# Two-element graph attention, 8 cores: the second element's second softmax layer without attention transposes

### What is the reference?

```python
def layer(h, params):                      # l = 0, 1, for each element
    u = jnp.einsum('bid,bjd->bij', h, h) / temper
    a = jax.nn.softmax(u, axis=-1)
    delta = a * adjacency_matrix
    attn = delta / (jnp.sum(delta, axis=-1, keepdims=True) + 1e-10)
    hl = h @ wl.T + b_l
    hs = h @ ws.T + b_s
    hr = h @ wr.T + b_r
    diag_a = jnp.diagonal(attn, axis1=1, axis2=2)
    ctx = (attn * upper) @ hl + diag_a[..., None] * hs + (attn * lower) @ hr
    o = (ctx - mean) / jnp.sqrt(var + LN_EPS) * g + beta
    return jax.nn.relu(o)
...
h = jnp.maximum(_layernorm(x, axis=-1), 0.0)
x = x + _L0_gnn_ref(h, adj, ...)           # the residual after l = 1
h = jnp.maximum(_layernorm(x, axis=-1), 0.0)
x = x + _L1_gnn_ref(h, adj, ...)           # l = 2, 3
```

### What does the change do?

(1, 1) joins `COLUMN_MAX`, so its D section has no transposes and its F section has the job "B". In layers of that form the four diagonals of maxima are made by ScalarE and no longer by VectorE. Of the first element's four residual tiles, VectorE adds 0 and 1 at step 3 of F(1, 1), and tiles 2 and 3 are taken through the relu by ScalarE and added by GpSimd. The statistics of the first element's next input move one step later in F(1, 1), their root on GpSimd and offset on VectorE with them, and ScalarE normalises behind the third attention block in H(1, 1).

```diff
-COLUMN_MAX = ((0, 1),)
+COLUMN_MAX = ((0, 1), (1, 1))
+
+POOL_ADDS = ((0, 1, 2), (0, 1, 3))
...
             def softmax_exp(b, l, t):
                 if (b, l) in COLUMN_MAX:
                     act.wait_ge(nmax_done.sem, nmax_done.at((b, l, t)))
+                    if t == 0 and max_row_done.index[(b, l, 0)]:
+                        act.wait_ge(full["B"].sem, max_row_done.index[(b, l, 0)])
+                    act.activation(max_diag[:, t * P:(t + 1) * P], ident[:, :], ACT.Copy,
+                                   scale=negmax[:, t:t + 1].bitcast(F32)).then_inc(max_diag_done.sem, 1)
                     act.activation(e[:, t, :], source_of("U", b, l, t)[:, :], ACT.Exp, bias=vecs["nmax"][:, b, l, t:t + 1],
...
+            def relu_out(b, l, t):
+                act.wait_ge(affine_done.sem, affine_done.at((b, l, t)))
+                act.activation(hs[:, t, :], hs[:, t, :], ACT.Relu).then_inc(relu_out_done.sem, 1)
...
                             value_hi(b, l, i)
+                        if ("F", b, l) in RESIDUAL_IN and NT <= i <= NT + 1:
+                            relu_out(*RESIDUAL_IN[("F", b, l)], i - NT + 2)
...
-                if s == "H" and soft and ("F", b, l) in STATS_IN:
-                    normalise_x(STATS_IN[("F", b, l)])
                 if s == "H" and (b, l) in COLUMN_MAX:
                     for t in range(2, NT + 1):
                         plain_att_hi(b, l, t)
+                        if t == 2 and ("F", b, l) in STATS_IN:
+                            normalise_x(STATS_IN[("F", b, l)])
...
-                    dve.wait_ge(resid_done.sem, resid_done.at((b, 1, t)))
+                    added = pool_added if (b, 1, t) in POOL_ADDS else resid_done
+                    dve.wait_ge(added.sem, added.at((b, 1, t)))
                 dve.bn_stats(xstats[:, t, :], xs[b][:, t, :]).then_inc(xstats_done.sem, 1)
...
-                    dve.tensor_scalar(max_diag[:, t * P:(t + 1) * P], ident[:, :], negmax[:, t:t + 1].bitcast(F32), None,
-                                      ALU.mult).then_inc(max_diag_done.sem, 1)
...
-                        if guest and 1 <= i <= NT:
-                            residual(*guest, i - 1)
+                        if guest and i == NT - 1:
+                            residual(*guest, 0)
+                            residual(*guest, 1)
                         if beside is not None:
-                            for t in {NT: (0, 1), NT + 1: (2, 3)}.get(i, ()):
+                            for t in {NT + 1: (0, 1), NT + 2: (2, 3)}.get(i, ()) if late else {NT: (0, 1), NT + 1: (2, 3)}.get(i, ()):
                                 stats_x(beside, 1, t)
-                            if i == NT + 1:
+                            if i == (NT + 2 if late else NT + 1):
                                 aggregate_x(beside, 1, TILES)
...
-                        if beside is not None and i == 2 * NT - 1:
+                        if beside is not None and i == 2 * NT - 1 and not late:
                             offset_x(beside, 1, TILES)
                         if late and i > NT:
                             diagonal_parts(b, l, i - NT - 1)
+                        if late and beside is not None and i == 2 * NT - 1:
+                            offset_x(beside, 1, TILES)
...
+                    if (b, l) == (1, 1):
+                        dve.wait_ge(pool_added.sem, pool_added.at(POOL_ADDS[-1]))
...
-                    pool.wait_ge(full["D"].sem, full["D"].at((1, 1, NT)))
+                    pool.wait_ge(full["U"].sem, full["U"].at((1, 1, NT - 1)))
...
+                    for t in TILES:
+                        if (*guest, t) in POOL_ADDS:
+                            pool.wait_ge(relu_out_done.sem, relu_out_done.at((*guest, t)))
+                            pool.tensor_tensor(xs[guest[0]][:, t, :], hs[:, t, :], xs[guest[0]][:, t, :],
+                                               ALU.add).then_inc(pool_added.sem, 1)
...
-                        if i == 2 * NT - 2 and beside is not None:
+                        if i == (NT - 1 if (b, l) in COLUMN_MAX else 2 * NT - 2) and beside is not None:
                             root_x(beside, 1, TILES)
```

More of the change, by code:

```diff
@@ L330, in program @@
         affine_done = signal("affine_done", [(b, l, t) for b, l in ends for t in TILES if (b, l, t) not in direct])
-        resid_done = signal("resid_done", [(b, l, t) for b, l in ends for t in TILES if (b, l, t) not in direct])
+        resid_done = signal("resid_done", [(b, l, t) for b, l in ends for t in TILES if (b, l, t) not in direct and (b, l, t) not in POOL_ADDS])
+        relu_out_done = signal("relu_out_done", POOL_ADDS)
+        pool_added = signal("pool_added", POOL_ADDS)
         xstats_done = signal("xstats_done", X_TILES)
```

### What does the profiler show before the change?

The page is one execution under the profiler, slowest core; times in us unless marked ns, Lnnn a source line. Parts: engine busy times, 40 slices in busy tenths (PEclk is TensorE's granted clock), DMA queues, the critical chain, the costliest instruction groups (busy, mean ns, idle before and its releaser), DMA issues.

```text
span 323.2 us, 4975 instructions; the slowest of 8 cores (322.3 to 323.2 us)
## 1 busy us (share of the span) xinstructions
PE 312.6 (97%) x1812; PEld 298.9 (92%) x1812; DVE 229.7 (71%) x613; ACT 145.0 (45%) x268; POOL 144.3 (45%) x161
## 2 busy tenths in 40 slices
PE   7999999999999999999999999999999999999990
PEld 5899999999998999999989999899998999889990
DVE  5799793885869986999978865445464464568676
ACT  2665306537186724738052480523925246152520
POOL 3562111108400362937524562605893077173745
PEclk9999999999999999999999999999999999999998
DMA  6999720000640011002313000000000000002002
GB/s 189 310 244 301 237 73 0 2 0 3 153 66 2 0 22 56 0 2 63 77 35 43 8 0 0 2 0 0 2 17 9 2 0 2 0 1 99 0 0 97
DMA packets 11111, 17.09 MB, mean 53 GB/s; under 512 B 848, under 2 KB 9040, under 8 KB 11088
## 3 DMA queue, kind: packets, MB, share of 16 engines
q1 hardware_dynamic: 10656, 16.20, 18.6%
q10 hardware_dynamic: 432, 0.59, 0.6%
HBM read 15.21 MB, written 1.57 MB: 52 GB/s over the span
## 4 chain that ended last, share of the span: by engine, by line
PE 92%; DVE 3%; DMA 2%; POOL 1%; ACT 1%; issue 0%; DVEq 0%; SPq 0%; POOLq 0%
PE bank L478 78%; PE bank L580 2%; PE bank L519 2%; PE bank L518 2%; PE bank L507 2%; DMA x<-in_x 2%; PE bank L545 1%; PE bank L649 1%; DVE bank L950 1%; PE bank L676 0%; PE bank L678 0%; PE bank L677 0%; PE bank L489 0%; PE bank L485 0%; PE bank L486 0%
## 5 line engine op out<-in xcount | busy, mean ns | idle before, releaser
L478 PE MATMUL bank<-whi,hThi 128*128 128x384 f32 x192 | 65.1, 339 | 0.3 <-DVE vlo L878 0.3
L478 PE MATMUL bank<-whi,hTlo 128*128 128x384 f32 x192 | 64.5, 336 | 0.0
L478 PE MATMUL bank<-wlo,hThi 128*128 128x384 f32 x192 | 64.5, 336 | 0.0
L1305 POOL TENSOR_TENSOR wlo<-wraw,whi 128x1152 fp32r<-128x1152 f32 x12 | 32.0, 2678 | 20.7 <-ACT whi L705 20.7
L478 PEld LDWEIGHTS bank<-whi,hThi 128*128 128x128 f32 x192 | 36.1, 188 | 1.2 <-DVE vlo L878 1.0
L790 ACT ACTIVATE vhi<-bank 128x512 fp32r<-128x512 f32 x24 | 14.2, 595 | 51.0 <-PE bank L478 51.0
L478 PEld LDWEIGHTS bank<-wlo,hThi 128*128 128x128 f32 x192 | 36.1, 188 | 0.2
L478 PEld LDWEIGHTS bank<-whi,hTlo 128*128 128x128 f32 x192 | 36.1, 188 | 0.0
L1423 POOL TENSOR_TENSOR e<-e,lower 128x128 f32<-128x128 f32 x16 | 11.4, 714 | 42.7 <-DVE e L1208 28.5
L478 PE MATMUL bank<-hThi,wlo 128*128 128x512 f32 x72 | 28.4, 394 | 0.0
L478 PE MATMUL bank<-hThi,whi 128*128 128x512 f32 x72 | 28.4, 394 | 0.0
(11 more groups left out here) (181 smaller groups left out, 793.1 us busy)
## 6 DMA issues: line engine op xcount, KB each, us to landing
adjT<-in_adj_t SPq DMA_DIRECT2D x2, 1024.0 KB, 12.2
adj<-in_adj SPq DMA_DIRECT2D x2, 1024.0 KB, 17.2
out_dram<-x SPq DMA_DIRECT2D x7, 192.0 KB, 2.1
x<-in_x SPq DMA_DIRECT2D x6, 192.0 KB, 6.6
wraw<-in_L_gnn_Wl SPq DMA_DIRECT2D x2, 576.0 KB, 12.0
wraw<-in_L_gnn_Wr SPq DMA_DIRECT2D x2, 576.0 KB, 11.2
wraw<-in_L_gnn_Ws SPq DMA_DIRECT2D x2, 576.0 KB, 11.3
wraw<-in_L_gnn_W_left SPq DMA_DIRECT2D x2, 576.0 KB, 4.3
```

Of the source, the lines that this page charges most:

```text
L478: ins = pe.matmul(dst, a, c, start=(k == 0), stop=(k == last))
L1305: pool.tensor_tensor(wlo[:, slot(l, s)], wraw[:, k % RAW_SLOTS], whi[:, slot(l, s)].bitcast(F32), ALU.subtract).then_inc(w_split.sem, 1)
```

### How long did it take before?

| | |
|---|---|
| time, median of 3 runs | 325.1 us (324.84 to 325.44) |
| the profiled execution's own time | 325.01 us |
| its span, the slowest of 8 cores | 323.2 us (322.3 to 323.2) |
| TensorE matmuls | 312.6 us busy, 97% of the span |
| VectorE | 229.7 us, 71% |
| ScalarE | 145.0 us, 45% |
| GpSimd | 144.3 us, 45% |
| granted TensorE clock, eight cores | 0.991 to 0.996 |

### What was expected?

TensorE was taken as the bound; the late normalised input starts its next transposes 3.25 us later, with no slack behind, so 325.1 + 3.2 = 328.3 us, range 326.4 to 329.8 us, chance of slower 0.87.

### Faster or slower?

New time over old: 1.016, so slower.

| | before | after |
|---|---|---|
| time, median of 5 runs | 324.86 us (324.84 to 325.44) | 330.14 us (329.58 to 331.74) |
| ratio, 95% interval | | 1.016 (1.0148 to 1.0172) |
| span of the profiled execution, slowest core | 323.2 us (322.3 to 323.2) | 328.2 us (325.7 to 328.2) |
| TensorE, VectorE, ScalarE busy | 312.6, 229.7, 145.0 us | 312.4, 232.7, 150.3 us |
| granted clock, eight cores | 0.991 to 0.996 | 0.986 to 0.996 |

The change costs about 5 us. TensorE's busy time is the same to 0.2 us although 20 transposes are gone, and the cores now differ by 2.5 us where they differed by 0.9.

What follows compares the result with a forecast made beforehand.

Steps and rivals of the forecast that it cites:

- TensorE bounds the kernel there: In the changed layer TensorE's chain of waits has no gap, so removing twenty attention transposes (2.18 us) is a direct gain.
- the normalised input would come late: First element's next input, normalised behind the third attention block, is ready at 151.9 us; TensorE's next transposes start 3.25 us later.
- the 3.25 us are the whole price: Next transposes start 3.25 us after 148.65 us, nothing behind wins it back: 325.1 + 3.2 = 328.3 us.
- the forecast's way to the other side: VectorE's additions fall into idle gaps, input in time: transposes saved less matmul and shift wait, 1.2 us, 323.9 us; faster 0.08.
- ScalarE's diagonals of maxima would give VectorE about 0.4 us back: Ahead of the third attention block, four diagonals moved to ScalarE give back about 0.4 us, an estimate, as value splits come later.
- the added residuals, statistics and aggregation: VectorE work ahead of the third attention block: two residuals 1.1 us, four statistics 2.0 us, aggregation about 0.6 us, an estimate.

### Why the prediction had the direction right and the size wrong

The prediction was 328.3 us (326.4 to 329.8), slower; measured were 330.14 us.

The main cause: the change puts more work on VectorE ahead of the first element's next input than TensorE has work to cover. TensorE, which is the bound, stops for 2.9 us ahead of the transposes of that input, where it had not stopped before, and on six of eight cores its clock falls to half behind that pause, which costs another 1.5 us of the time. The 2.18 us of attention transposes taken away bring nothing against this, as the added matmul and three new waits in the same layer take some 2.4 us.

- That TensorE bounds the kernel there, and that the normalised input would come late because VectorE gets residuals, statistics and shifts in one queue: right. The input was forecast ready 23.0 us behind the layer's first row maximum (151.9 against 128.86 us); it was used 22.9 us behind it (151.39 against 128.47). The start of the transposes was forecast 3.25 us later than before and came 3.1 us later on the core compared. With 1.4 us less on VectorE (the statistics over 8 of 384 columns) they came 1.4 us sooner. About 0.9 us of the stop lie in ScalarE's order, as it copies an attention block ahead of the normalising after the input's offset is there; no run moved that alone.
- That the 3.25 us are the whole price, "325.1 + 3.2": this is the step that failed. It took a pause of TensorE at its length, with no term for the clock behind it. After the pause the granted clock was 0.52 for 3.5 us on the slowest core, and the twelve transposes took 2.79 us instead of 1.31. With 13 matmuls that nothing reads in the pause, the transposes started as late as ever but took 1.42 us on the slowest core and no more on the others, and the time fell from 330.14 to 328.64 us; that is the forecast to 0.4 us. The Trainium skill, "TensorE: Matmul & The Clock Gate", section "What's actually happening", has it that the clock is throttled by default and that activity releases the throttle; the trace agrees, with 0.52 behind the idle stretch and 1.00 once matmuls had run again, though on two cores the clock stayed at 1.00 behind the same pause.
- That the kernel would take 323.9 us if the input were there in time, a net gain of about 1.2 us (the forecast's way to the other side): wrong. With another, earlier input normalised in its place, GpSimd's split of one weight kept as late as in the changed kernel, and all of VectorE's work kept, the kernel took 326.98 us, as the product of attention and values then waits for attention halves from the same VectorE queue: its first fifteen matmuls took 4.02 us instead of 2.56. With the shorter statistics as well it took 325.32 us, 1.0006 (0.9996 to 1.0015) of the time before. So even then the 2.18 us of transposes taken away bring nothing: with the input free alone, TensorE reaches the next transposes 38.92 us behind the last ones, against 38.72 us before. What stands against the gain in the trace is the new matmul of the maxima and three waits for VectorE to empty a bank, ahead of value products; counted from start to start they take 0.8 us (the matmul with the first wait), 1.1 and 0.4 us. No run took away the first two; the third went with the shorter statistics, and the transposes then came 0.4 us sooner. The forecast shows no rows for its 1.2 us. The first element's layer, in the same form, has one such wait; in the changed layer two residual tiles, 1.02 us on VectorE, stand right ahead of the shift, and the longest wait is the one behind these.
- That ScalarE's diagonals of maxima would give VectorE about 0.4 us back: not seen. The first element's layer got the same move and gained nothing: its third attention block is copied 17.20 us behind its first row maximum, against 17.22 before, and its transposes come 37.59 us behind the ones ahead, before and after. That the third block of the changed layer came 20.4 us behind the first row maximum (148.85 against 128.47 us), with 20.5 forecast, is luck in this term: other terms were a little too large, as the added residuals, statistics and aggregation take some 3.5 us from start to start and not 3.7, and a wait of VectorE of 0.21 us that the first element's layer has is not there.

### What carries over to other kernels?

Where one engine is busy nearly all the time, a removed 2 us is a gain only if what the others must deliver at the new, earlier time is there: lay the queue of the engine that feeds it out up to that point, and price a pause of TensorE at its length and once more for the clock behind it. Where the pause can't be avoided, matmuls that nothing reads kept the clock up here and were worth 1.5 us. When an experiment frees one wait, look what the freed engine does sooner: here the earlier rounding of a weight sent GpSimd's split into VectorE's way and hid the effect looked for.

### What did the runs show of the hardware?

- A pause of TensorE of 2.9 us was followed by the lower clock on six of eight cores, and one of 1.9 us, in the kernel with the shorter statistics, on two of eight, each within one execution. The time goes by the slowest core, so it shows nearly the full cost in both cases, and the runs of the changed kernel spread over 2.2 us, against 0.6 us before.
- A VectorE subtraction of 512 columns with both inputs in SBUF took 3.12 us instead of 0.67 while GpSimd ran a subtraction of 1152 columns, and ended about half a microsecond behind it. The same half took 0.67 us once the split was kept later. In the kernel before, the same split stands beside most of the five halves (147.58 to 150.24 us, the halves 148.01 to 151.09), but these read a PSUM bank, and took 3.08 us together, as its timelines of VectorE and GpSimd show. The Trainium skill, "GPSIMD Engine Reference", section "1. Specifications", names contention of GpSimd with VectorE instructions that have two SBUF inputs; the traces agree, with 3.12 us against 0.67. The form without transposes thus also exposes VectorE's attention halves to GpSimd's split, when the two meet.

```profile
148.01 3.08 DVE L1260 TENSOR_TENSOR attTlo<-bank,attThi 128x512 fp32r<-128x512 f32 x5 [0.39 <-ACT attThi L846]
...
147.58 2.66 POOL L1305 TENSOR_TENSOR wlo<-wraw,whi 128x1152 fp32r<-128x1152 f32 x1 [3.87 <-ACT whi L705]
```
